# Edge lists written from the adjacency build, layer normalisation by a statistics instruction, and rows of counts copied out in three pieces

## The chip, the core and the metric

The kernel runs on one core of a Trainium2 chip. A core has TensorE (PE, matrix products into the eight banks of PSUM; PEld is its weight load), VectorE (DVE), ScalarE (ACT), GpSimd (POOL) and SyncE (SP), each with a queue of its own, and DMA engines that move data between SBUF and HBM. The engines run side by side and meet at semaphores. The metric is device time in microseconds (us); lower is better.

## The reference, cut to what matters

Four graph networks run one after another over 3125 nodes (128 features) and 50000 edges; each is added to its input and layer-normalised:

```python
x = _layernorm(x + graph_transformer_2_layers(x, ...), axis=-1)   # each layer ends in a layer norm with gain and shift
x = _layernorm(x + sage(x, src, dst, ...), axis=-1)
x = _layernorm(x + gated_graph_3_rounds(x, edge_index, ...), axis=-1)
x = _layernorm(x + gat_2_layers(x, edge_index, ...), axis=-1)

def _layernorm(x, axis=-1, eps=1e-05):
    m = jnp.mean(x, axis=axis, keepdims=True)
    v = jnp.var(x, axis=axis, keepdims=True)
    return (x - m) / jnp.sqrt(v + eps)
```

So there are six layer norms over 3125 x 128 values. The sage, gated-graph and second GAT layers sum over all edges. For them the kernel counts once how many edges run between each pair of nodes.

## The kernel before

Nodes stand in NT = 25 tiles of 128 (NP = 3200); X is an SBUF tile [128, 25, 128] in float32. Edges are bucketed by the tile of their target into T = 416 groups of 128, the *edge tiles*, sorted inside each. Every stage is a block: all engines meet at a barrier at its end. The program has no planner: order is the code's order on each engine, and semaphores written by hand.

Three stages matter here.

**The list loop** is the second half of `sort_tiles`. It writes two lists of one-hot matrices to HBM, 16 edge tiles at a time, alternating between two halves h = 0, 1 of its buffers (26 half-steps). For `order.gather`, TensorE spreads the targets over 128 columns (L596) and VectorE compares them with the partition's number into `ohb` (L575). For `order.scatter`, VectorE compares the same targets with a row of numbers into `ohs` (L578). SP sends both (L610, L613) and each buffer waits for its own last transfer (`s_w`, `s_ws`).

**The count loop** is `adjacency`. For each edge tile VectorE makes two float16 one-hots, `hot_d` (128 x 128, target, L1686) and `hot_s` (128 x 3200, source, L1687), in a ring of 4. TensorE multiplies them (L1704): 7 matmuls fill banks 0 to 6 of PSUM, which add up from tile to tile. At the last edge tile of each node tile ScalarE copies the running sum out in two pieces, banks 0 to 3 (L1719) and 4 to 6 (L1720), and SP stores a row (L1727). TensorE's next tile waits with its bank 0 for the first piece and with bank 4 for the second (`s_cum`). Every 16 edge tiles TensorE's sequencer takes a branch (L1695) and loads 16 tile numbers into registers (L1696).

**`layer_norm`** sums X (L797), scales the sum (L798), subtracts the mean (L799), squares on ScalarE (L813), sums again (L801), adds epsilon (L802), takes the root on ScalarE (L815), inverts it (L804) and multiplies (L805); the two in the transformer also apply gain and shift (L807, L808). `Chain.link` makes VectorE wait for the instruction just issued; `mark` only counts it, `settle` waits for all that were marked.

Of the kernel before, what the change touches and what calls it, by code (L numbers as in the profile page):

```python
# [14 lines left out]
ds = bass.ds  # L15
# [371 lines left out]
def sort_tiles(nc, k, order):  # L387
# [9 lines left out]
    with ExitStack() as ctx:  # L397
# [140 lines left out]
        s_wide, s_oh, s_w, s_ohs, s_ws = (pair_of(n) for n in ("s_wide", "s_oh", "s_w", "s_ohs", "s_ws"))  # L538
# [6 lines left out]
        ohs = sb("ohs", [P, 2, G2, P], BF16)  # L545
        with nc.Block() as block:
            @block.vector
            def _(dve):
# [53 lines left out]
            def _(sp):  # L602
                free(sp, *s_w, *s_ws, by=16)
# [3 lines left out]
                with sp.Fori(0, R2) as i:  # L607
                    for h in range(2):
# [12 lines left out]
class Kit:  # L621


    def __init__(self, nc, ctx, s):
# [17 lines left out]
        self.got = 0  # L642
        self.s_iota = ctx.enter_context(nc.semaphore("s_iota"))
# [137 lines left out]
def layer_norm(nc, k, name, x, gain=None, shift=None):  # L781

    s = k.s
    NT = s.NT
    with ExitStack() as ctx:
        sq = ctx.enter_context(nc.sbuf_tensor(f"{name}_sq", [P, NT, D], F32))
        m = ctx.enter_context(nc.sbuf_tensor(f"{name}_m", [P, NT], F32))
        v = ctx.enter_context(nc.sbuf_tensor(f"{name}_v", [P, NT], F32))
        r = ctx.enter_context(nc.sbuf_tensor(f"{name}_r", [P, NT], F32))
        s_d = ctx.enter_context(signal(nc, f"{name}_s_d"))  # L790
        s_x = ctx.enter_context(signal(nc, f"{name}_s_x"))
        s_a = ctx.enter_context(signal(nc, f"{name}_s_a"))
        with nc.Block() as block:
            @block.vector
            def _(dve):
                c = Chain(dve, s_d)
                c.link(dve.tensor_reduce(m[:, :], x[:, :, :], AX.X, ALU.add))  # L797
                c.link(dve.tensor_scalar(m[:, :], m[:, :], 1.0 / D, None, ALU.mult))  # L798
                dve.tensor_tensor(x[:, :, :], x[:, :, :], over_last(m[:, :], D), ALU.subtract).then_inc(s_x, 1)  # L799
                dve.wait_ge(s_a, 1)  # L800
                c.link(dve.tensor_reduce(v[:, :], sq[:, :, :], AX.X, ALU.add))  # L801
                dve.tensor_scalar(v[:, :], v[:, :], 1.0 / D, LN_EPS, ALU.mult, ALU.add).then_inc(s_x, 1)  # L802
                dve.wait_ge(s_a, 2)
                c.link(dve.reciprocal(r[:, :], r[:, :]))  # L804
                c.link(dve.tensor_tensor(x[:, :, :], x[:, :, :], over_last(r[:, :], D), ALU.mult))  # L805
                if gain is not None:
                    c.link(dve.tensor_tensor(x[:, :, :], x[:, :, :], over_mid(gain, NT), ALU.mult))  # L807
                    c.link(dve.tensor_tensor(x[:, :, :], x[:, :, :], over_mid(shift, NT), ALU.add))  # L808

            @block.scalar  # L810
            def _(act):
                act.wait_ge(s_x, 1)
                act.activation(sq[:, :, :], x[:, :, :], ACT.Square).then_inc(s_a, 1)  # L813
                act.wait_ge(s_x, 2)
                act.activation(r[:, :], v[:, :], ACT.Sqrt).then_inc(s_a, 1)  # L815
# [829 lines left out]
def adjacency(nc, k, order, counts):  # L1645
# [6 lines left out]
    half = 4 * 512  # L1652
    acc = flat(k.psum[:, :, :])
    with ExitStack() as ctx:
# [8 lines left out]
        hot_s = sb("hot_s", [P, RING, NP], F16)  # L1663
        hot_d = sb("hot_d", [P, RING, P], F16)
        zero = sb("zero", [P, 512], F16)
        cum = sb("cum", [P, 3, NP], F32)
        s_wide, s_hot, s_zero, s_tile, s_d = (sem(n) for n in ("s_wide", "s_hot", "s_zero", "s_tile", "s_d"))
        s_cum = [sem(f"s_cum{h}") for h in range(2)]
        s_st = [sem(f"s_st{h}") for h in range(3)]
        with nc.Block() as block:  # L1670
            @block.gpsimd
            def _(pool):
                pool.iota(wide[:, :], [[1, NP]], base=-(NP // 2), channel_multiplier=0,
                          allow_small_or_imprecise_dtypes=True).then_inc(s_wide, 1)

            @block.vector
            def _(dve):
# [4 lines left out]
                with dve.Fori(0, T // RING) as i:  # L1682
                    for q in range(RING):
                        t = ds(i * RING + q, 1)
                        dve.wait_ge(s_tile, i * RING + (q + 1))
                        dve.tensor_scalar(hot_d[:, q, :], k.iota16[:, 0:P], order.local[:, t], None, ALU.is_equal)  # L1686
                        dve.tensor_scalar(hot_s[:, q, :], wide[:, :], node[:, t], None, ALU.is_equal).then_inc(s_hot, 1)  # L1687
# [940 lines left out]
```

## Time and profile before

| | |
|---|---|
| time, median of 3 runs | 5465.73 us (5456.86 to 5473.19) |
| the profiled execution: time, and its span | 5457.64 us, 5455.8 us |
| busy share of the span: PE, PEld, DVE, ACT, POOL | 71%, 44%, 64%, 26%, 26% |
| granted TensorE clock, mean | 0.787 |
| list loop and its tail | 540 to 660 us |
| count loop | 660 to 1430 us |
| layer norms | six, at 2354.9, 3283.7, 3333.0, 3658.8, 4274.3 and 5428.4 us |

The span is the part of the execution that the trace covers, 1.8 us less than its time. Times in rows are from the span's start. A granted clock of 1 means TensorE's higher level, 2.4 GHz, and 0.5 its lower, 1.2 GHz. Shares of busy time are means over stages that have different limits, so a change in one stage is read from the rows of that stage.

### The profile page before, as it was taken

The page shows a single profiled execution, that of the slowest core. Times are in us where ns is not written, and L with a number is a line of the kernel's source. Part 1 is how long each engine was busy: PE and PEld are TensorE (multiplying, and loading weights), DVE is VectorE, ACT ScalarE, POOL GpSimd, SP SyncE. Part 2 cuts the span into 40 slices and gives each one's busy share as a digit, 9 for nine tenths or more (in the row PEclk, how much of TensorE's full clock was granted, in tenths as well). Part 3 has the DMA queues.
Part 4 walks back from the last instruction along what each step waited for, and adds up shares of the span by engine and source line. Part 5 has one row for each costly group of instructions (what it writes and reads, how often), then busy time and mean ns, then how long its engine had stood idle before and what let it go on. Part 6 is the DMA issues. An engine that isn't in the chain of part 4 may idle for free. (4 is left out here: it accounts for less than half of the span.)

```text
span 5455.8 us, 80566 instructions
## 1 busy us (share of the span) xinstructions
PE 3849.6 (71%) x20241; PEld 2390.5 (44%) x20242; DVE 3501.6 (64%) x6694; ACT 1414.4 (26%) x3187; POOL 1397.6 (26%) x1359
## 2 busy tenths in 40 slices
PE   2678588877696766669567664858999467773576
PEld 0335343333343655434456542434444345542465
DVE  8987976665564777665477756760110456667798
ACT  2530000111012333112233312320110245552355
POOL 0420000000004777100677700000000177771000
PEclk7985599998897676779676777979999766776777
DMA  0000400112226666203666614956556255552441
GB/s 5 0 0 6 196 12 36 56 77 84 72 85 225 182 184 183 52 13 137 203 183 185 182 22 133 320 163 249 196 210 241 66 166 161 158 160 58 146 121 48
DMA packets 339207, 678.53 MB, mean 124 GB/s; under 512 B 49532, under 2 KB 239997, under 8 KB 316541
## 3 DMA queue, kind: packets, MB, share of 16 engines
q1 hardware_dynamic: 279165, 512.31, 27.6%
q0 software_dynamic: 59904, 164.51, 11.2%
q8 instruction: 71, 1.16, 0.1%
q14 instruction: 67, 0.55, 0.0%
HBM read 509.90 MB, written 166.75 MB: 124 GB/s over the span
## 5 line engine op out<-in xcount | busy, mean ns | idle before, releaser
L1037 POOL DMA_INDIRECT g_e_got<-relation_table,g_e_idx x832 | 804.0, 966 | 722.8 <-issue 689.3
L1037 POOL DMA_INDIRECT ga_e_got<-gat_table,ga_e_idx x416 | 468.0, 1125 | 1318.4 <-ACT ga_e_idx L957 1192.3
L1704 PE MATMUL psum<-adj_hot_s,adj_hot_d 128*128 128x512 f16 (+1 forms) x2912 | 620.5, 376 | 137.1 <-issue 85.8
L1137 PE MATMUL psum<-g_e_wtd,g_e_hot 128*128 128x136 f32 x1664 | 538.1, 427 | 95.8 <-DVE g_e_wtd L1295 89.9
L1704 PEld LDWEIGHTS psum<-adj_hot_s,adj_hot_d 128*128 128x128 f16 x2912 | 276.7, 102 | 481.5 <-issue 155.7
L1137 PE MATMUL psum<-ga_e_wtd,ga_e_hot 128*128 128x260 f32 x832 | 387.6, 595 | 117.5 <-DVE ga_e_wtd L1295 117.2
L1687 DVE TENSOR_SCALAR adj_hot_s<-adj_wide,adj_node 128x3200 f16<-128x3200 f16 x416 | 435.7, 1047 | 0.0
L1137 PEld LDWEIGHTS psum<-g_e_wtd,g_e_hot 128*128 128x128 f32 x1664 | 370.6, 279 | 121.0 <-DVE g_acc L1308 57.5
L1089 PE MATMUL psum<-g_q,g_e_hot_q 128*128 x2496 | 379.6, 276 | 61.9 <-DVE g_e_prod L1176 42.5
L1958 PE MATMUL psum<-ggn_adj_buf,ggn_M 128*128 128x512 f32 (+1 forms) x1050 | 403.7, 547 | 2.5 <-PEq L653 2.5
L1089 PEld LDWEIGHTS psum<-g_q,g_e_hot_q 128*128 128x128 bf16 x2496 | 285.8, 126 | 118.5 <-issue 67.6
L963 ACT ACTIVATE g_e_msg<-g_e_got 128x512 f32<-128x512 f32 x208 | 131.1, 630 | 697.1 <-DVE g_e_wtd L1295 634.2
L1176 DVE TENSOR_TENSOR g_e_prod<-g_e_got,psum 128x512 f32<-128x512 f32 x208 | 142.9, 687 | 231.9 <-DMA g_e_got<-relation_table,g_e_idx 231.2
L1958 PEld LDWEIGHTS psum<-ggn_adj_buf,ggn_M 128*128 128x128 f32 x1050 | 188.1, 190 | 218.1 <-issue 218.1
L2402 PE MATMUL psum<-gat_h,gd_w 128*128 128x129 f32 x1250 | 217.4, 338 | 85.0 <-DVE gd_w L2322 81.6
L1468 PE MATMUL psum<-g_p_xm,g_p_w 128*128 128x512 f32 (+1 forms) x672 | 262.8, 554 | 8.6 <-DVE g_p_xm L1528 8.6
L1686 DVE TENSOR_SCALAR adj_hot_d<-iota,by_dst_local 128x128 f16<-128x128 f16 x416 | 105.9, 255 | 251.1 <-PE psum L1704 202.0
L1308 DVE TENSOR_TENSOR g_acc<-g_acc,psum 128x136 f32 x832 | 241.5, 290 | 33.5 <-DVE g_acc L1308 27.3
L1973 DVE COPY ggn_a_t<-psum 128x512 f32<-128x512 f32 x9 | 6.2, 692 | 400.0 <-PE psum L1958 400.0
L1719 ACT ACTIVATE adj_cum<-psum 128x2048 f32<-128x2048 f32 x25 | 46.9, 1877 | 829.3 <-PE psum L1704 829.3
L1452 POOL MEMSET g_acc<- 128x3400 f32 x2 | 5.9, 2932 | 949.8 <-POOLq L1385 785.8
L2402 PEld LDWEIGHTS psum<-gat_h,gd_w 128*128 128x128 f32 x1250 | 195.0, 242 | 107.5 <-DVE gd_w L2322 105.9
(477 smaller groups left out, 7116.5 us busy)
## 6 DMA issues: line engine op xcount, KB each, us to landing
ggn_adj_buf<-adjacency_t SPq DMA_DIRECT2D x75, 1600.0 KB, 7.3
relation_table<-g_p_out SPq DMA_DIRECT2D x50, 1024.0 KB, 3.9
adjacency<-adj_cum SPq DMA_DIRECT2D x25, 1600.0 KB, 5.2
gd_ring<-adjacency_t SPq DMA_DIRECT2D x125, 320.0 KB, 3.0
g_e_hot_q<-by_dst_gather SPq DMA_DIRECT2D x208, 128.0 KB, 2.6
g_e_hot<-by_dst_scatter SPq DMA_DIRECT2D x52, 512.0 KB, 4.3
g_e_hot_p<-by_dst_gather SPq DMA_DIRECT2D x208, 128.0 KB
nb_cum<-adjacency SPq DMA_DIRECT2D x25, 1024.0 KB
```

Of the source, the lines that this page charges most:

```text
L963: act.activation(msg[:, b, q, :, :], got[:, q, :, lo:hi], ACT.Copy).then_inc(s_kept[q], 1)
L1037: pool.indirect_dma_start(got[:, q, u, :], None, table[:, :], bass.IndirectOffsetOnAxis(ap=idx[:, q, u:u + 1], axis=0)).then_inc(s_got[q], 16)
L1089: last = pe.matmul(k.psum[:, Q_BANK + q % 2, u * qw:(u + 1) * qw], hot_q[:, q, u * P:(u + 1) * P], queries[:, part, ds(tile_of * qw, qw)], ...
L1137: pe.matmul(k.psum[:, SUM_BANK + u, 0:FW], hot[:, b, q * GRP + u, :], wtd[:, q, u, :], start=True, stop=True).then_inc(s_sum[u], 1)
L1176: dve.tensor_tensor(pr, got[:, q, :, 0:D], ps, ALU.mult).then_inc(s_used[q], 1)
L1308: dve.tensor_tensor(to, to, k.psum[:, SUM_BANK + u, 0:FW], ALU.add).then_inc(s_acc[u], 1)
L1468: last = pe.matmul(k.psum[:, b, 0:m], w[:, which, t, :], xm[:, i % 2, at:at + m], start=t == 0, stop=t == types - 1)
L1686: dve.tensor_scalar(hot_d[:, q, :], k.iota16[:, 0:P], order.local[:, t], None, ALU.is_equal)
L1687: dve.tensor_scalar(hot_s[:, q, :], wide[:, :], node[:, t], None, ALU.is_equal).then_inc(s_hot, 1)
L1704: last = pe.matmul(k.psum[:, b, 0:n], hot_d[:, q, :], hot_s[:, q, at:at + n], start=False, stop=False, skip_group_check=True)
L1958: pe.matmul(k.psum[:, b, 0:n], M[:, j, :], stream.buf[:, q, at:at + n], start=j == 0, stop=j == NT - 1).then_inc(stream.s_used, 1)
L2402: last = pe.matmul(k.psum[:, 2 * (b % 2) + u // 3, (u % 3) * C:(u % 3 + 1) * C], w[:, g % BUF, u * P:(u + 1) * P], h[:, t, 2:D + 3], start ...
```

## The change

In the list loop the `ohs` compare, its buffers, its semaphores and its transfer are gone. In the count loop both one-hots become bfloat16 (`wide`, which they are compared with, stays float16). `hot_d` grows from a ring of 4 to two halves of 16, and GpSimd sends each half to `order.scatter`; VectorE waits for a half's last transfer (`s_list`) before it fills the half again. VectorE's loop body grows from 4 to 32 edge tiles, with the first 32 written out ahead of it; TensorE's grows from 16 to 32, still with 16 tile numbers loaded at a time. ScalarE copies a row of counts out in three pieces, banks 0 to 1, 2 to 3 and 4 to 6, each as soon as the last tile's matmuls have passed those banks (`s_part`), and TensorE's next tile waits for each. In `layer_norm`, 25 statistics instructions give mean and variance; after that VectorE normalises the 13 even node tiles and ScalarE the 12 odd ones.

```diff
@@ sort_tiles
-                        dve.wait_ge(s_ws[h], i * 16 + 16)
-                        dve.tensor_tensor(ohs[:, h, :, :], over_mid(k.iota[:, :], G2),
-                                          over_last(order.local[:, ds(i * (2 * G2) + h * G2, G2)], P),
-                                          ALU.is_equal).then_inc(s_ohs[h], 1)
...
-                        sp.wait_ge(s_ohs[h], i + 1)
-                        sp.dma_start(order.scatter[:, ds(i * (2 * G2 * P) + h * (G2 * P), G2 * P)],
-                                     flat(ohs[:, h, :, :])).then_inc(s_ws[h], 16)
@@ layer_norm, VectorE
-                c.link(dve.tensor_reduce(m[:, :], x[:, :, :], AX.X, ALU.add))
-                c.link(dve.tensor_scalar(m[:, :], m[:, :], 1.0 / D, None, ALU.mult))
-                dve.tensor_tensor(x[:, :, :], x[:, :, :], over_last(m[:, :], D), ALU.subtract).then_inc(s_x, 1)
-                dve.wait_ge(s_a, 1)
-                c.link(dve.tensor_reduce(v[:, :], sq[:, :, :], AX.X, ALU.add))
-                dve.tensor_scalar(v[:, :], v[:, :], 1.0 / D, LN_EPS, ALU.mult, ALU.add).then_inc(s_x, 1)
-                dve.wait_ge(s_a, 2)
-                c.link(dve.reciprocal(r[:, :], r[:, :]))
-                c.link(dve.tensor_tensor(x[:, :, :], x[:, :, :], over_last(r[:, :], D), ALU.mult))
+                for t in range(NT):
+                    c.mark(dve.bn_stats(stats[:, t, :], x[:, t, :]))
+                c.settle()
+                even, odd = stats[:, :, 1], stats[:, :, 4]
+                c.mark(dve.tensor_tensor(gap[:, :], even, odd, ALU.subtract))
+                c.mark(dve.tensor_tensor(v[:, :], stats[:, :, 2], stats[:, :, 5], ALU.add))
+                c.mark(dve.tensor_tensor(m[:, :], even, odd, ALU.add))
+                c.settle()
+                c.link(dve.tensor_tensor(gap[:, :], gap[:, :], gap[:, :], ALU.mult))
+                c.link(dve.scalar_tensor_tensor(v[:, :], gap[:, :], D / 4.0, v[:, :], ALU.mult, ALU.add))
+                dve.tensor_scalar(v[:, :], v[:, :], 1.0 / D, LN_EPS, ALU.mult, ALU.add).then_inc(s_var, 1)
+                c.mark(dve.tensor_scalar(m[:, :], m[:, :], 0.5, None, ALU.mult))
+                dve.wait_ge(s_root, 1)
+                c.mark(dve.reciprocal(r[:, :], r[:, :]))
+                c.settle()
+                dve.scalar_tensor_tensor(back[:, :], m[:, :], -1.0, r[:, :], ALU.mult, ALU.mult).then_inc(s_back, 1)
+                for t in range(0, NT, 2):
+                    c.mark(dve.tensor_scalar(x[:, t, :], x[:, t, :], m[:, t:t + 1], r[:, t:t + 1], ALU.subtract, ALU.mult))
@@ layer_norm, ScalarE
-                act.activation(sq[:, :, :], x[:, :, :], ACT.Square).then_inc(s_a, 1)
...
+                act.wait_ge(s_back, 1)
+                for t in range(1, NT, 2):
+                    last = act.activation(x[:, t, :], x[:, t, :], ACT.Identity, bias=back[:, t:t + 1], scale=r[:, t:t + 1])
+                last.then_inc(s_norm, 1)
@@ adjacency
+    cuts = ((0, 2), (2, 4), (4, 7))
-        hot_s = sb("hot_s", [P, RING, NP], F16)
-        hot_d = sb("hot_d", [P, RING, P], F16)
+        hot_s = sb("hot_s", [P, RING, NP], BF16)
+        hot_d = sb("hot_d", [P, 2, BATCH, P], BF16)
...
+                with pool.Fori(0, T // (2 * BATCH)) as i:
+                    for h in range(2):
+                        pool.wait_ge(s_hot, i * (2 * BATCH) + (h + 1) * BATCH)
+                        pool.dma_start(order.scatter[:, ds(i * (2 * BATCH * P) + h * (BATCH * P), BATCH * P)],
+                                       flat(hot_d[:, h, :, :])).then_inc(s_list[h], 16)
...
+                            if u == 0 and not first:
+                                dve.wait_ge(s_list[h], i * 16)
...
-                            if b in (0, 4):
-                                pe.wait_ge(s_cum[b // 4], node_tile[u] + 1)
+                                for piece, (lo, _) in enumerate(cuts):
+                                    if b == lo:
+                                        pe.wait_ge(s_cum[piece], node_tile[u] + 1)
...
+                                for piece, (_, hi) in enumerate(cuts[:-1]):
+                                    if b == hi - 1:
+                                        last.then_inc(s_part[piece], 1)
```

On VectorE, this is one round of the list loop (two half-steps) before; `st_` is the stage's prefix, and the bracket names the semaphores that an instruction waits for:

```order
L574 ISA [waits st_s_wide0]
L575 TENSOR_SCALAR st_ohb<-psum,iota_p 128x2048 [waits st_s_w0]
L578 ISA [waits st_s_ws0]
L578 TENSOR_TENSOR st_ohs<-iota,by_dst_local 128x2048
L575 TENSOR_SCALAR st_ohb<-psum,iota_p 128x2048 [waits st_s_w1,st_s_wide1]
L578 ISA [waits st_s_ws1]
L578 TENSOR_TENSOR st_ohs<-iota,by_dst_local 128x2048
L571 REGISTER_ALU
L571 COMPARE_AND_BRANCH
```

and this is the same round of the changed kernel (its L574 is the old L575):

```order
L573 ISA [waits st_s_wide0]
L574 TENSOR_SCALAR st_ohb<-psum,iota_p 128x2048 [waits st_s_w0]
L574 TENSOR_SCALAR st_ohb<-psum,iota_p 128x2048 [waits st_s_w1,st_s_wide1]
L570 REGISTER_ALU
L570 COMPARE_AND_BRANCH
```

The two `ohs` compares and their waits are gone; each `ohb` compare now follows the one before it directly.

On TensorE, this is the head of a batch and its first edge tile in the count loop before (`adj_` is the stage's prefix; `adj_s_cum0` is the first piece):

```order
L1696 TENSOR_LOAD by_dst_tile
L1696 ISA x32
L1700 REGISTER_ALU
L1703 REGISTER_ALU [waits adj_s_hot]
L1704 MATMUL psum<-adj_hot_s,adj_hot_d 128x512 [waits adj_s_cum0]
L1704 MATMUL psum<-adj_hot_s,adj_hot_d 128x512 x3
L1704 MATMUL psum<-adj_hot_s,adj_hot_d 128x512 [waits adj_s_cum1]
L1704 MATMUL psum<-adj_hot_s,adj_hot_d 128x512
L1704 MATMUL psum<-adj_hot_s,adj_hot_d 128x128
```

and the same of the changed kernel:

```order
L1718 TENSOR_LOAD by_dst_tile
L1718 ISA x32
L1722 REGISTER_ALU
L1726 REGISTER_ALU [waits adj_s_hot]
L1727 MATMUL psum<-adj_hot_s,adj_hot_d 128x512 [waits adj_s_cum0]
L1727 MATMUL psum<-adj_hot_s,adj_hot_d 128x512
L1727 MATMUL psum<-adj_hot_s,adj_hot_d 128x512 [waits adj_s_cum1]
L1727 MATMUL psum<-adj_hot_s,adj_hot_d 128x512
L1727 MATMUL psum<-adj_hot_s,adj_hot_d 128x512 [waits adj_s_cum2]
L1727 MATMUL psum<-adj_hot_s,adj_hot_d 128x512
L1727 MATMUL psum<-adj_hot_s,adj_hot_d 128x128
```

The load of tile numbers is the same; a third wait stands before bank 2. On ScalarE, this is one copy of a row before (`by_dst_first` holds where a node tile begins), and the start of the next:

```order
L1713 TENSOR_LOAD by_dst_first
L1713 ISA x2
L1714 REGISTER_ALU
L1719 ACTIVATE adj_cum<-psum 128x2048 [waits adj_s_tile]
L1720 ACTIVATE adj_cum<-psum 128x1152
```

and of the changed kernel:

```order
L1738 TENSOR_LOAD by_dst_first
L1738 ISA x2
L1743 REGISTER_ALU
L1744 ACTIVATE adj_cum<-psum 128x1024 [waits adj_s_part0]
L1744 ACTIVATE adj_cum<-psum 128x1024 [waits adj_s_part1]
L1744 ACTIVATE adj_cum<-psum 128x1152 [waits adj_s_tile]
```

Only the third piece now waits for the whole tile.

## Rows read from the trace of the kernel before

**Rows 1.** Windows of the count loop: stretch, us, busy time by engine, PEclk, DMA share, GB/s.

```profile
685.00:785.00 100.00, 88.50 (x440) 40.96 (x439) 76.03 (x125) 0.00 (x0) 0.00 (x0) 0.97 0.00 0
785.00:1420.00 635.00, 512.56 (x2388) 227.18 (x2387) 412.20 (x678) 69.57 (x48) 0.00 (x0) 0.91 0.15 62
```

**Rows 2.** Timeline, list loop: start, us, engine, line, operation, tiles, count [idle before].

```profile
638.92 2.35 DVE L575 TENSOR_SCALAR st_ohb<-psum,iota_p 128x2048 bf16<-128x2048 f32 x1
641.18 2.29 DVE L578 TENSOR_TENSOR st_ohs<-iota,by_dst_local 128x2048 bf16<-128x2048 f32 x1
...
641.41 2.20 PE L596 MATMUL psum<-st_ident,st_node 128*128 128x128 f16 x16 [2.25 <-DVE st_ohb L575]
641.43 0.34 SPq L610 DMA_DIRECT2D by_dst_gather<-st_ohb  x1
```

**Rows 3.** Line L575: count, ns min/median/max, first and last start in us.

```profile
L575 DVE TENSOR_SCALAR st_ohb<-psum,iota_p x26: 2346/2348/2354, 540.8 to 652.3; 128x2048 bf16<-128x2048 f32 x26
```

**Rows 4.** DMA issues: tiles, engine, count, KB each, median us from issue to landing.

```profile
by_dst_gather<-st_ohb SPq DMA_DIRECT2D x26, 512.0 KB, 2.6
```

**Rows 5.** Timeline of VectorE at the start of the count loop.

```profile
666.35 0.25 DVE L1686 TENSOR_SCALAR adj_hot_d<-iota,by_dst_local 128x128 f16<-128x128 f16 x1
...
667.47 0.25 DVE L1686 TENSOR_SCALAR adj_hot_d<-iota,by_dst_local 128x128 f16<-128x128 f16 x1
...
674.97 0.26 DVE L1686 TENSOR_SCALAR adj_hot_d<-iota,by_dst_local 128x128 f16<-128x128 f16 x1
...
676.32 0.25 DVE L1686 TENSOR_SCALAR adj_hot_d<-iota,by_dst_local 128x128 f16<-128x128 f16 x1
```

**Rows 6.** TensorE's waits between 660 and 1430 us: us in total, times, longest us.

```profile
PE psum L1704 <- issue: 85.8, 24, 6.7
PE psum L1704 <- ACT adj_cum L1719: 48.1, 24, 2.8
```

**Rows 7.** Line L1695 on TensorE's sequencer: ns min/median/max, first and last start.

```profile
L1695 PEldq COMPARE_BRANCH  x26: 76/208/211, 687.6 to 1417.9; - x26
```

**Rows 8.** Timeline of TensorE and ScalarE at the first copy of a row of counts.

```profile
795.90 1.52 PE L1704 MATMUL psum<-adj_hot_s,adj_hot_d 128*128 128x512 f16 x7 [2.85 <-issue]
797.46 1.88 ACT L1719 ACTIVATE adj_cum<-psum 128x2048 f32<-128x2048 f32 x1 [274.92 <-PE psum L1704]
799.23 1.12 ACT L1720 ACTIVATE adj_cum<-psum 128x1152 f32<-128x1152 f32 x1
799.39 6.81 PE L1704 MATMUL psum<-adj_hot_s,adj_hot_d 128*128 128x512 f16 x33 [1.97 <-ACT adj_cum L1719]
```

**Rows 9.** Groups by line: operation, tiles, count | busy us, mean ns | idle before.

```profile
L1547 DVE CAST g_q<-g_p_x_t 128x1600 bf16<-128x1600 f32 x4 | 3.9, 983 | 0.0
L1037 POOL DMA_INDIRECT g_e_got<-relation_table,g_e_idx x832 | 804.0, 966 | 722.8 <-issue 689.3 <-ACT g_e_idx L957 32.0 <-ACT g_e_msg L963 1.5
```

**Rows 10.** Tile bd_oh_t, of an earlier stage: ns min/median/max, first and last start.

```profile
L317 DVE TENSOR_SCALAR bd_oh_t<-iota,bd_tcol x400: 312/317/1105, 118.3 to 351.0; 125x416 f16<-125x416 f16 x134
```

**Rows 11.** Timeline of ScalarE in that stage.

```profile
200.24 1.28 ACT L355 ACTIVATE bd_put<-bd_oh_p,bd_U 125x128 f16<-125x128 f16 x4 [1.06 <-issue]
```

**Rows 12.** Timeline of VectorE and ScalarE through the last layer norm.

```profile
5426.53 0.87 DVE L2332 SCALAR_TENSOR_TENSOR X<-psum,gd_part,X 128x128 f32<-128x128 f32 x3
...
5428.44 3.49 DVE L797 TENSOR_REDUCE gat_ln_m<-X 128x25 f32<-128x3200 f32 x1 [0.32 <-PEq L2264]
5431.96 0.18 DVE L798 TENSOR_SCALAR gat_ln_m<-gat_ln_m 128x25 f32<-128x25 f32 x1
5432.17 3.49 DVE L799 TENSOR_TENSOR X<-X,gat_ln_m 128x3200 f32<-128x3200 f32 x1
...
5442.34 0.23 ACT L815 ACTIVATE gat_ln_r<-gat_ln_v 128x25 f32<-128x25 f32 x1 [2.47 <-DVE gat_ln_v L802]
5442.60 0.32 DVE L804 RECIPROCAL gat_ln_r<-gat_ln_r 128x25 f32<-128x25 f32 x1 [0.29 <-ACT gat_ln_r L815]
5442.95 3.49 DVE L805 TENSOR_TENSOR X<-X,gat_ln_r 128x3200 f32<-128x3200 f32 x1
```

More of the change, by code:

```diff
@@ L642, in __init__ @@
         self.got = 0
+        self.s_list = [ctx.enter_context(nc.semaphore(f"s_list{h}")) for h in range(2)]
         self.s_iota = ctx.enter_context(nc.semaphore("s_iota"))
@@ L785, in layer_norm @@
     with ExitStack() as ctx:
[L786 to L792, printed above, removed]
+        stats = ctx.enter_context(nc.sbuf_tensor(f"{name}_stats", [P, NT, 6], F32))
+        m, gap, v, r, back = (ctx.enter_context(nc.sbuf_tensor(f"{name}_{n}", [P, NT], F32))
+                              for n in ("m", "gap", "v", "r", "back"))
+        s_d, s_var, s_root, s_back, s_norm = (ctx.enter_context(signal(nc, f"{name}_{n}"))
+                                              for n in ("s_d", "s_var", "s_root", "s_back", "s_norm"))
         with nc.Block() as block:
@@ L1651, in adjacency @@
     parts = columns_of(NP)
-    half = 4 * 512
+    cuts = ((0, 2), (2, 4), (4, 7))
     acc = flat(k.psum[:, :, :])
@@ L1681, in _, with compare @@
                 dve.wait_ge(s_wide, 1)
[L1682 to L1687, printed above, removed]
+                def compare(i, first):
+                    for h in range(2):
+                        for u in range(BATCH):
+                            t = ds(i * (2 * BATCH) + (h * BATCH + u), 1)
+                            if u == 0 and not first:
+                                dve.wait_ge(s_list[h], i * 16)
+                            dve.wait_ge(s_tile, i * (2 * BATCH) + (h * BATCH + u + 1))
+                            dve.tensor_scalar(hot_d[:, h, u, :], k.iota16[:, 0:P], order.local[:, t], None, ALU.is_equal)
+                            dve.tensor_scalar(hot_s[:, u % RING, :], wide[:, :], node[:, t], None, ALU.is_equal)\
+                                .then_inc(s_hot, 1)
+                compare(0, True)
+                with dve.Fori(1, T // (2 * BATCH)) as i:
+                    compare(i, False)
             @block.tensor
             def _(pe):
-                free(pe, s_tile, by=RING)
+                free(pe, s_tile, *s_part, by=RING)
                 pe.wait_ge(s_zero, 1)
@@ L1711, in _ @@
                 for j in range(NT):
-                    if j < NT - 1:
-                        end = act.value_load(order.first[0:1, j + 1:j + 2], min_val=0, max_val=T)
-                        act.wait_ge(s_tile, end + RING)
-                    else:
-                        act.wait_ge(s_tile, T + RING)
+                    end = T if j == NT - 1 else act.value_load(order.first[0:1, j + 1:j + 2], min_val=0, max_val=T)
                     if j >= 3:
                         act.wait_ge(s_st[j % 3], 16 * (j // 3))
-                    act.activation(cum[:, j % 3, 0:half], acc[:, 0:half], ACT.Copy).then_inc(s_cum[0], 1)
-                    act.activation(cum[:, j % 3, half:NP], acc[:, half:NP], ACT.Copy).then_inc(s_cum[1], 1)
+                    for h, (lo, hi) in enumerate(cuts):
+                        at = slice(lo * 512, min(hi * 512, NP))
+                        act.wait_ge((s_part + [s_tile])[h], end + RING)
+                        act.activation(cum[:, j % 3, at], acc[:, at], ACT.Copy).then_inc(s_cum[h], 1)
             @block.sync
@@ L1724, in _ @@
                 for j in range(NT):
-                    for h in range(2):
+                    for h in range(len(cuts)):
                         sp.wait_ge(s_cum[h], j + 2)
```

42 lines of the change are left out of this document (23 added, 19 removed).

## The prediction

> **What bounds the kernel now.** The program is a row of blocks with a barrier behind each, so each stage is read by itself and the savings add up. I looked at busy time by window first, then at the waits and the timeline inside the three stages that change.
>
> In the list loop the timeline shows VectorE without a pause: the `ohb` compare, then 2.26 us later the `ohs` compare. TensorE is idle 2.25 us before its group of 16 matmuls, and SP sends in between [rows 2]. 25 half-steps from 540.8 to 652.3 us are 4.46 us each [rows 3]. VectorE is the bound.
>
> In the count loop it is TensorE. Left to itself VectorE starts a new pair of one-hots every 1.12 us (666.35 to 667.47), but soon every 1.35 us (674.97 to 676.32), the pace of TensorE's seven matmuls [rows 5]. Beyond that TensorE waits 85.8 us in 24 pauses for "issue" and 48.1 us in 24 for ScalarE's copy [rows 6]. The "issue" pauses stand once per 16 edge tiles, where the sequencer takes its branch [rows 7] and loads tile numbers. The third loss is the clock: 0.97 of full while there are no copies (685 to 785 us), 0.91 from then on [rows 1].
>
> A layer norm is one chain: four passes of 3.49 us over X on VectorE, the square on ScalarE between them, and small steps; the last runs from 5428.44 to 5442.95 + 3.49 = 5446.44, so 18.0 us [rows 12].
>
> **The list loop.** It loses 26 compares. What is late next? A half's compare can start again when TensorE has refilled its banks and when its transfer has landed. TensorE: compare 2.35, matmuls 0.14 later (641.27 to 641.41), 2.20 long, hand-over about 0.05: 4.75 us [rows 2]. Transfer: compare 2.35, issue 0.16 later, landing 2.6 [rows 4], hand-over 0.1: 5.2 us. VectorE needs 2 x 2.26 = 4.5 us for both halves. So the transfer sets the round of two half-steps at 5.2 us, 2.6 each: 25 x (4.46 - 2.6) = 46.5 us. The tail loses an `ohs` compare: before, 2.26 + 2.29 us of VectorE, now 2.35 and SP's 0.16: 2.1 us. Together **48.6 us**; 57 if VectorE stays the bound (25 x 2.2 + 2), 43 if a landing takes 3.0.
>
> **The count loop, copies.** Before: the last tile of a row starts at 795.90 and needs 1.35, so TensorE could go on at 797.25; it does at 799.39, after 2.14 us. Its bank 4 could follow at 800.25 and ScalarE's second piece ends at 800.35: 0.1 more [rows 8]. After: let the last tile start at 0; a bank takes 0.216. Banks 0 and 1 are through at 0.43, and ScalarE starts 0.2 later (it starts at 797.46 for a tile through at 797.25). A piece of 1024 columns costs 1.02 us (interpolated between 1.88 for 2048 and 1.12 for 1152); the next starts 0.1 before it ends, as 799.23 does before 799.34. So the pieces end at 1.65, 2.55 and 3.55. TensorE reaches bank 0 at 1.35 and waits to 1.70, bank 2 at 2.13 and waits to 2.60, bank 4 at 3.03 and waits to 3.60: 0.35 + 0.47 + 0.57 = 1.4 us instead of 2.24. 24 times 0.84 is **20 us**. The last copy ends 1.8 us earlier, since only its third piece is left when the last tile is through: **1.8**. Bounds: if each hand-over takes 0.2 more, 6; if none takes any time (0.35 less), 28.
>
> **Branch.** 13 of 26 are gone, each 0.21 us [rows 7] and about 0.15 of register work with it: **4.7 us**, at most 6, at least 0. The register loads stay, so most of the 85.8 us stays.
>
> **Clock.** From 0.97 to 0.91 the share of time at the lower level rises from 6% to 18% of 635 us [rows 1]. That is 114 us, of which TensorE is busy 0.81; half is lost, 46 us. If only the early share stayed, two thirds would return, 31 us. The pauses that come with copies become shorter and split, but don't go: I take **20 us**, between 0 and 31.
>
> **bfloat16 and GpSimd's transfers.** VectorE's pair has 0.23 us to spare per tile and leads by up to four tiles, so I cost both at nothing, with this cover. No row has a float16 to bfloat16 compare. The nearest are the present one, 3200 in 1.05 us, and a cast from float32 to bfloat16, 1600 in 0.98 us [rows 5, 9]; I take the first, since both tiles still hold 2-byte values. [...]
>
> A GpSimd instruction does hold such a compare: L317 takes 0.32 us, but up to 1.11 beside GpSimd's work [rows 10]. GpSimd's only DMAs here cost it 0.97 us each [rows 9]. 26 holds of about 1 us end inside VectorE's lead of four tiles, 5.4 us. The Trainium skill (SBUF — State Buffer, Who interferes with whom) tells of the other direction, which speaks against this change: GpSimd shares a port pair with VectorE's two-port modes, and a DMA that it issues waits for its descriptors while such compares run. No row here shows that. By the row, GpSimd holds VectorE and the sum stays; by the page, VectorE holds GpSimd, and the sum rises by what the second rival works out.
>
> **Layer norm.** No row has the statistics instruction. 128 elements in a single pass come every 0.26 us ((0.87 - 0.35) / 2 for L2332) [rows 12]; I take that: 25 x 0.26 + 0.1 = 6.6 us. At twice that it would be 13.1; at two elements per cycle 5. Then three small steps in a row 0.45, three linked ones at 0.21 (5431.96 to 5432.17), the root 0.26, the inverse 0.35, `back` 0.21 [rows 12]: 8.5 us. The table load is not on this way: ScalarE is idle at the start. Then ScalarE normalises 12 tiles. With one pointer operand four such take 1.28 us, 0.39 for one and 0.30 from one to the next [rows 11]; these have two. I take 0.46 and 0.37, 4.5 us (3.7 to 5.5). VectorE's 13 need at most 13 x 0.26 = 3.4 and hide behind them. 8.5 + 4.5 + 0.1 = 13.1, so 4.9 us less, six times: **29 us**. Gain and shift stay.
>
> **Sum.** 48.6 + 20 + 1.8 + 4.7 + 20 + 29.4 = 124.5. From the profiled execution's 5457.6 us that is **5333 us**. The median of the three runs is 8 us above the profiled one, inside their own spread of 16; a difference under 0.3% (16 us) can't be told from none.
>
> **Rivals.**
> - *The bfloat16 compare slows, and VectorE becomes the bound.* This is the one that can end above the old time. The rest saves about 78 us outside the count loop, so the total is back at the start when that loop gains 78 us, to some 832 for 416 tiles: at 2.0 us per pair. At two elements per cycle (the cast: about 0.15 + 3200 x 0.52 ns) a pair takes 1.95 us, the loop 811 instead of 754, the total 5437. At one per cycle (3.49 us for 3200 [rows 12]) a pair takes 3.6, the loop 1500, the total some 6125. For it: a type changes. Against: both stay 2-byte.
> - *GpSimd's transfers come late and VectorE waits for them.* GpSimd has 16 tiles, at least 21 us, for a transfer. If it only got through when VectorE stands still, VectorE would wait 1.0 + 2.6 us and then need 1.1 for a pair; TensorE has 5.4 us in hand. So nothing, or with a landing of 4.3 us about 1.5 us, 24 times: 5333 to 5370. For it: VectorE is busy 1.25 of each 1.35 us. Against: it needs a wait on GpSimd longer than those 16 tiles. The page of the Trainium skill named above would have it so.
> - *The statistics instruction takes two passes.* 6.5 us more in each norm, which then loses 1.6: 5372.
> - *The copies shorten nothing that counts,* because the clock stays where it is: 5353.
>
> **Chances.** The forecast, with its terms off by their bounds (and the clock, which is inside them), 0.77; late transfers 0.08; two passes 0.08; a compare at half rate 0.05; at a quarter 0.02. The terms' bounds reach from 43 + 6 + 2 + 0 + 0 + 10 to 57 + 28 + 2 + 6 + 31 + 38 us saved, 5295 to 5397; that all err to one side is unlikely. I give 5290 to 5385, which takes in the late transfers and the two passes, and leaves out the slow compares and the far ends. Faster is what the first three cases hold, 0.93. The compare at half rate lies 0.4% under the old time, so its 0.05 is shared: same 0.03, slower 0.02, and with the quarter rate slower 0.04.
>
> **What would show it.** The list loop's `ohb` compares 2.6 us apart, each behind a landing. In the count loop, hot_s still 1.05 us; TensorE's wait for copies three short ones, about 34 us in all; "issue" near 81; the clock above 0.93. Statistics at 0.26 us each; a norm of 13 us that ends on ScalarE. I am wrong if hot_s takes longer than 1.3 us, if VectorE waits on the list's semaphore for more than 5 us, or if the statistics take 0.4 us or more.

## The result, and the profile after

The changed kernel takes 5329.98 us (median of 4 runs, 5323.85 to 5333.61). The kernel before takes 5461.3 us on the same chip, so the ratio is 0.9756, 95% interval 0.9735 to 0.9776: 124 us less in the profiled executions (spans 5455.8 and 5331.9 us). The forecast was 5333. It is right in total, but two terms were wrong by some 10 us each in opposite directions, and that they cancel is luck.

The list loop answers to [rows 2 to 4]. These are its timeline (start, us, engine, line, operation; in brackets the idle time before and what ended it), its line (count: ns min/median/max, first and last start) and its transfer (count, KB each, median us from issue to landing):

```profile
561.39 2.21 PE L591 MATMUL psum<-st_ident,st_node 128*128 128x128 f16 x16 [0.32 <-DVE st_ohb L574]
561.54 2.35 DVE L574 TENSOR_SCALAR st_ohb<-psum,iota_p 128x2048 bf16<-128x2048 f32 x1 [0.29 <-DMA by_dst_gather<-st_ohb]
564.16 2.35 DVE L574 TENSOR_SCALAR st_ohb<-psum,iota_p 128x2048 bf16<-128x2048 f32 x1 [0.28 <-DMA by_dst_gather<-st_ohb]
```

```profile
L574 DVE TENSOR_SCALAR st_ohb<-psum,iota_p x26: 2340/2350/2353, 540.9 to 606.2; 128x2048 bf16<-128x2048 f32 x26
by_dst_gather<-st_ohb SPq DMA_DIRECT2D x26, 512.0 KB, 2.6
```

A half-step takes (606.2 - 540.9) / 25 = 2.61 us, and each compare starts behind a landing, as forecast. The count loop's first matmul starts at 618.7 instead of 666.9: 48.2 us. These are the matmuls of that loop before and after (first and last start), and the compare that makes `hot_s` after:

```profile
L1704 PE MATMUL psum<-adj_hot_s,adj_hot_d x2912: 218/379/635, 666.9 to 1421.1; 128*128 128x512 f16 x168, 128*128 128x128 f16 x27
L1727 PE MATMUL psum<-adj_hot_s,adj_hot_d x2912: 219/379/634, 618.7 to 1339.1; 128*128 128x512 bf16 x168, 128*128 128x128 bf16 x27
L1703 DVE TENSOR_SCALAR adj_hot_s<-adj_wide,adj_node x416: 1044/1046/1054, 616.6 to 1334.2; 128x3200 bf16<-128x3200 f16 x139
```

Windows of the count loop, ahead of the copies and with them (columns as in [rows 1]):

```profile
640.00:740.00 100.00, 89.17 (x451) 41.59 (x450) 78.08 (x129) 0.00 (x0) 3.35 (x4) 0.98 0.06 22
740.00:1335.00 595.00, 498.91 (x2340) 218.26 (x2339) 406.61 (x669) 71.09 (x72) 15.89 (x20) 0.93 0.20 85
```

TensorE's waits there, against [rows 6] ("issue" is time in which the engine waited for nothing that the profile shows):

```profile
PE psum L1727 <- issue: 89.5, 26, 6.6
PE psum L1727 <- ACT adj_cum L1744: 20.7, 67, 0.4
```

And the first copy of a row, against [rows 8]:

```profile
744.30 1.52 PE L1727 MATMUL psum<-adj_hot_s,adj_hot_d 128*128 128x512 bf16 x7 [2.47 <-issue]
744.94 2.96 ACT L1744 ACTIVATE adj_cum<-psum 128x1024 f32<-128x1024 f32 x3 [222.32 <-PE psum L1727]
...
746.02 0.61 PE L1727 MATMUL psum<-adj_hot_s,adj_hot_d 128*128 128x512 bf16 x2 [0.20 <-ACT adj_cum L1744]
...
746.94 0.61 PE L1727 MATMUL psum<-adj_hot_s,adj_hot_d 128*128 128x512 bf16 x2 [0.31 <-ACT adj_cum L1744]
...
747.96 4.23 PE L1727 MATMUL psum<-adj_hot_s,adj_hot_d 128*128 128x512 bf16 x21 [0.42 <-ACT adj_cum L1744]
```

By starts, as the forecast reckoned: the last tile starts at 744.30, so bank 0 could follow at 745.65 and does at 746.02, 0.37 later; bank 2 is 0.48 late, bank 4 0.58. The forecast had 0.35, 0.47 and 0.57. (The idle times in brackets are smaller, since each is counted from the modelled end of a matmul.) The compares kept their rate, and VectorE never waits for the list's semaphore.

The last layer norm answers to [rows 12]:

```profile
5311.21 4.93 DVE L789 BATCH_NORM_STATS2 gat_ln_stats<-X 128x6 f32<-128x128 f32 x25 [0.32 <-PEq L2288]
5316.18 0.20 DVE L792 TENSOR_TENSOR gat_ln_gap<-gat_ln_stats 128x25 f32<-128x25 f32 x1
...
5317.29 0.23 ACT L815 ACTIVATE gat_ln_r<-gat_ln_v 128x25 f32<-128x25 f32 x1 [4.83 <-DVE gat_ln_v L798]
5317.55 0.32 DVE L801 RECIPROCAL gat_ln_r<-gat_ln_r 128x25 f32<-128x25 f32 x1 [0.21 <-ACT gat_ln_r L815]
...
5318.00 3.42 DVE L805 TENSOR_SCALAR X<-X,gat_ln_m,gat_ln_r 128x128 f32<-128x128 f32 x13
5318.12 4.73 ACT L818 ACTIVATE X<-X,gat_ln_back,gat_ln_r 128x128 f32<-128x128 f32 x12 [0.60 <-DVE gat_ln_back L803]
```

It takes 11.64 us (5311.21 to 5322.85) where it took 18.0, and ends on ScalarE.

Where the 123.9 us of the spans came from, by starts and ends in the two traces:

| part | forecast | measured |
|---|---|---|
| list loop | 48.6 | 48.2 |
| count loop, first to last matmul, 754.2 to 720.3 us | 44.7 | 33.9 |
| last copy | 1.8 | 0.8 |
| six layer norms, 6.4 us each | 29.4 | 38 |
| everything else | 0 | 3 |

### The profile page after: what moved, and what is told of

Its sections match the earlier page's. It is cut to its first block and busy times, and to the rows that moved or that the text cites. A ratio compares the mean times of both kernels' runs of the same rounds, so it can differ in the third digit from the quotient of the medians.

```text
span 5331.9 us, 80609 instructions
## 1 busy us (share of the span) xinstructions
PE 3841.2 (72%) x20241; PEld 2389.8 (45%) x20242; DVE 3417.0 (64%) x6908; ACT 1427.5 (27%) x3278; POOL 1410.2 (26%) x1385
## 5 line engine op out<-in xcount | busy, mean ns | idle before, releaser
L1041 POOL DMA_INDIRECT ga_e_got<-gat_table,ga_e_idx x416 | 454.7, 1093 | 1297.2 <-ACT ga_e_idx L961 1170.7
L1727 PE MATMUL psum<-adj_hot_s,adj_hot_d 128*128 128x512 bf16 (+1 forms) x2912 | 613.6, 371 | 110.2 <-issue 89.5
L1141 PE MATMUL psum<-g_e_wtd,g_e_hot 128*128 128x136 f32 x1664 | 549.9, 433 | 93.3 <-DVE g_e_wtd L1299 92.1
L1727 PEld LDWEIGHTS psum<-adj_hot_s,adj_hot_d 128*128 128x128 bf16 x2912 | 271.6, 101 | 452.9 <-issue 144.1
L1703 DVE TENSOR_SCALAR adj_hot_s<-adj_wide,adj_node 128x3200 bf16<-128x3200 f16 x416 | 435.4, 1047 | 0.2 <-issue 0.2
L1744 ACT ACTIVATE adj_cum<-psum 128x1024 f32<-128x1024 f32 (+1 forms) x75 | 74.1, 1060 | 744.8 <-PE psum L1727 744.8
L1702 DVE TENSOR_SCALAR adj_hot_d<-iota,by_dst_local 128x128 bf16<-128x128 f16 x416 | 105.6, 254 | 216.8 <-PE psum L1727 167.3
L1141 PEld LDWEIGHTS psum<-ga_e_wtd,ga_e_hot 128*128 128x128 f32 x832 | 176.8, 261 | 130.6 <-issue 105.3
```

Source lines behind the costliest of these rows:

```text
L1041: pool.indirect_dma_start(got[:, q, u, :], None, table[:, :], bass.IndirectOffsetOnAxis(ap=idx[:, q, u:u + 1], axis=0)).then_inc(s_got[q], 16)
L1141: pe.matmul(k.psum[:, SUM_BANK + u, 0:FW], hot[:, b, q * GRP + u, :], wtd[:, q, u, :], start=True, stop=True).then_inc(s_sum[u], 1)
L1702: dve.tensor_scalar(hot_d[:, h, u, :], k.iota16[:, 0:P], order.local[:, t], None, ALU.is_equal)
L1703: dve.tensor_scalar(hot_s[:, u % RING, :], wide[:, :], node[:, t], None, ALU.is_equal)\
L1727: last = pe.matmul(k.psum[:, b, 0:n], hot_d[:, h, u, :], hot_s[:, u % RING, at:at + n], start=False, stop=False, skip_group_check=True)
```

## Experiments

All ratios are to the kernel before, run beside. Each edit is against the changed kernel, unless said otherwise.

**One part at a time.** First only the list: the new `adjacency`, with two pieces, and the layer norm of before.

```diff
-    cuts = ((0, 2), (2, 4), (4, 7))
+    cuts = ((0, 4), (4, 7))
...
+                    act.wait_ge(s_tile, end + RING)
...
-                        act.wait_ge((s_part + [s_tile])[h], end + RING)
```

> Only the list is moved (with it the bfloat16 one-hots, GpSimd's transfers and the loop of 32 edge tiles); layer norms and copies in two pieces as before. If the terms add up as the trace of the changed kernel has them: 48 us from the list loop and 3 to 5 from the 13 branches, so 51 to 53 us faster than before (0.990 to 0.991), with the copies' wait back at about 2.1 us each. If the moved list costs the count loop something that the shorter copies hide in the changed kernel (a slower compare, VectorE held by GpSimd's transfers): the first matmul of the count loop 48 us earlier, but less than 45 us of the total.

Measured: 5412.94 us, 0.9909 (0.9893 to 0.9925), some 50 us faster. The first matmul starts at 618.8, and the count loop takes 749.0 us instead of 754.2, with the clock low for the same 116 us of it. So the moved list costs the count loop nothing that shows. Of the 5.2 us, 3.0 are seen at the branches: 13 heads of batches have none any more, eight of these stand clear of a row's store, and there the pause is 0.37 us shorter. The rest is not traced to them: single pauses beside a store changed by up to 3 us, some shorter and some longer.

Second, the kernel before with the new `layer_norm` alone:

```diff
@@ before
-                c.link(dve.tensor_reduce(m[:, :], x[:, :, :], AX.X, ALU.add))
...
+                for t in range(NT):
+                    c.mark(dve.bn_stats(stats[:, t, :], x[:, t, :]))
...
```

> Only the layer norm is new. By the trace of the changed kernel, whose last norm takes 11.6 us where it took 18.0, 6 times 6.3: 38 us faster than before (0.993). By the prediction's own term (statistics 0.26 us apart, norm 13.1 us) 29 us (0.9946). If something of it is given back behind the block (a table load on ScalarE that the next stage waits for, gain and shift later): under 25 us.

Measured: 5422.69 us, 0.9926 (0.9912 to 0.9940), 40 us faster (33 to 48). The term was 38, not 29.

Third, the changed kernel with two pieces behind the whole tile (the first diff, with the new layer norm):

> The changed kernel with two pieces, both behind the whole tile, as before. By the terms: 24 waits longer by 0.83 us, 20 us; the last copy 1.8 us later; and the clock, if it is the pieces that bring it back, 12 us: about 34 us slower than the changed kernel, clock in the count loop back at 0.91 to 0.92. If the clock's gain belongs to the other edits (fewer branches, bfloat16): about 22 us slower, clock at 0.93. If the pieces save nothing because TensorE waits elsewhere instead: under 8 us.

Measured: 5373.45 us, 0.9833 (0.9820 to 0.9847), 43 us slower than the changed kernel by the medians and 36 in the profiled executions, where the count loop takes 756.8 us instead of 720.3, 36.5 us more. That is some 20 by the copies and some 15 by the clock, which is at 0.90 where it was 0.93 (its matmuls, and windows as above):

```profile
L1726 PE MATMUL psum<-adj_hot_s,adj_hot_d x2860: 219/379/634, 618.7 to 1375.5; 128*128 128x512 bf16 x161, 128*128 128x128 bf16 x30
640.00:740.00 100.00, 88.74 (x435) 41.33 (x441) 76.57 (x127) 0.00 (x0) 2.70 (x4) 0.97 0.05 21
740.00:1370.00 630.00, 510.75 (x2299) 225.93 (x2339) 406.81 (x669) 69.59 (x48) 16.54 (x21) 0.90 0.19 80
```

So the clock's gain belongs to the pieces: it is low for 116 to 133 us of the loop in the four traces with two pieces (before, list alone, norm alone, this one) and for 96 us in the one with three. Its size can't be read closely, since the first kernel of this group runs the same count loop in 749.0 us with the clock low for 116 us, this one in 756.8 with 133.

**What the pause at a batch is.** The largest loss that was left is "issue" (89.5 us), and of the 20 falls of the granted clock from 1 to 0.5 in this loop 19 lie inside a pause at a batch's head or at most 1.2 us behind it; none comes with a copy. (Before, 13 of 24 came with such a pause and 11 with a copy's of 2.1 us.) TensorE's sequencer shows what it is. These are its rows for the line that loads the tile numbers (count: ns min/median/max):

```profile
L1718 PEldq FUSED_REGOPS  x429: 42/146/165, 613.9 to 1315.5; - x143
L1718 PEldq SEQ_ASSERT  x416: 18/18/32, 614.1 to 1315.7; - x139
L1718 PEldq TENSOR_LOAD <-by_dst_tile x26: 1102/1107/3842, 612.6 to 1309.6; - x26
```

One load takes 1.1 us, and after it 16 pairs of register work follow 0.28 us apart, 5.6 us in all; the pause is 2.6 to 3.0 us, so matmuls that were queued ahead hide some 3 us. Loading four at a time tests this:

```diff
+    RING, BATCH, LOAD = 4, 16, 4
...
                         for u in range(BATCH):
+                            if u % LOAD == 0:
+                                _, node_tile = nc.values_load_multi_w_load_instructions(
+                                    order.tile[0:1, ds(i * (2 * BATCH) + (h * BATCH + u), LOAD)],
+                                    engines=(mybir.EngineType.PE,), min_val=0, max_val=NT - 1)
...
-                                        pe.wait_ge(s_cum[piece], node_tile[u] + 1)
+                                        pe.wait_ge(s_cum[piece], node_tile[u % LOAD] + 1)
```

> The changed kernel, but TensorE's sequencer loads the tile numbers 4 at a time instead of 16 (104 loads instead of 26). Theory: the pause of 2.6 to 3.0 us is the sequencer's own work (a load of 1.1 us and 16 times 0.28 of register work, 5.6 us) less some 3 us of matmuls that are queued ahead; with 4 numbers the work is 2.2 us and lies inside that cover, so the pauses of 90 us fall to 20 or less, and the clock rises a little: 65 to 95 us faster than the changed kernel. Rival: each load drains the queue, and costs a pause whatever it loads; 104 pauses of over 1.5 us are 60 us or more slower. Second rival: the pause is the fetching of code or the wait for VectorE, and stays: within 10 us.

Measured: 5218.35 us, 0.9552 (0.9540 to 0.9565), 112 us faster than the changed kernel; the count loop takes 609.3 us. Its matmuls, its loads, its waits and windows:

```profile
L1728 PE MATMUL psum<-adj_hot_s,adj_hot_d x2860: 219/379/634, 617.8 to 1227.1; 128*128 128x512 bf16 x161, 128*128 128x128 bf16 x30
L1720 PEldq TENSOR_LOAD <-by_dst_tile x104: 330/335/912, 612.6 to 1218.5; - x104
PE psum L1728 <- ACT adj_cum L1745: 22.9, 72, 0.6
PE psum L1728 <- issue: 8.1, 7, 1.2
```

```profile
640.00:740.00 100.00, 98.60 (x503) 46.65 (x511) 88.77 (x146) 2.96 (x3) 3.36 (x4) 1.00 0.10 40
740.00:1225.00 485.00, 452.21 (x2244) 204.54 (x2284) 395.65 (x650) 68.14 (x69) 16.30 (x21) 1.00 0.24 99
```

The pauses are gone, and the clock stays at its higher level. My 65 to 95 us fell short by the clock, which gave back all that it had cost. The rival, a pause for every load, is out: 104 loads cost less than 26. So is the second, by which the pauses would have stayed. Eight at a time (LOAD = 8) asks how far the cover, the time of the matmuls queued ahead, reaches:

> Tile numbers loaded 8 at a time. A load of 4 took 0.335 us and one of 16 1.1, so one of 8 about 0.59; with 8 times 0.28 that is 2.8 us of sequencer work, at the edge of the cover of some 3 us that 16 showed (5.6 less 2.6). Expected: pauses of 0 to 0.3 us at the 52 heads where nothing else comes together, up to 15 us in all, and a total within 20 us of the kernel with 4. If the cover were only what a load of 4 needs (1.5 us), pauses of 1.3 us, some 65 us in all.

Measured: 5246.94 us in one run, the count loop 637.1 us, 28 us longer than with four. "issue" grows to 16.4 us, waits for VectorE's compare to 11.0 (3.0 with four), and the clock is at 0.98 from 740 to 1250 us:

```profile
PE psum L1728 <- issue: 16.4, 7, 2.6
PE psum L1728 <- DVE adj_hot_s L1703: 11.0, 12, 2.4
```

So eight lie at the edge, and there the clock charges as well; my 20 us were too few.

**The copies without those pauses.** Four numbers, and two pieces as in the first diff:

> As the kernel that loads four numbers at a time, but the rows of counts leave in two pieces behind the whole tile, as before. Here no pause at a batch's head blurs the copies. If a copy's pause costs only its own length: 24 times 0.73 us more (2.13 for 0.36 + 0.47 + 0.58) and 2.4 for the second piece, and 1.8 at the end, 22 us slower than with three pieces, the clock still at 1.0 in the count loop. If single pauses of 2.1 us are enough to bring the clock down, as the pauses of 2.6 to 3.0 us at the batches were seen to precede its falls: the clock at 0.95 or less, and 35 us slower or more.

Measured: 5253.05 us, 0.9614 (0.9601 to 0.9627), 35 us slower than with three pieces; the count loop 638.9 us, 29.6 more, the clock at 0.97 between 740 and 1250 us (1.00 with three):

```profile
740.00:1250.00 510.00, 455.74 (x2225) 207.98 (x2263) 393.54 (x647) 66.66 (x46) 15.60 (x20) 0.97 0.23 94
```

It lies between the two theories. Some 20 of the 29.6 are the waits, and the other 10 fit the clock: it fell seven times, each time within 1.2 us behind a copy's pause of 2.1 us, and was low for 27 us. With three pauses of 0.4 to 0.6 us in place of each it never fell in this loop.

**GpSimd's transfers with a quarter of the cover.** Four numbers, and `hot_d` in halves of 4:

```diff
-        hot_d = sb("hot_d", [P, 2, BATCH, P], BF16)
+        hot_d = sb("hot_d", [P, 2, LOAD, P], BF16)
...
+                    for g in range(2 * BATCH // LOAD):
+                        pool.wait_ge(s_hot, i * (2 * BATCH) + (g + 1) * LOAD)
...
-                            if u == 0 and not first:
-                                dve.wait_ge(s_list[h], i * 16)
+                            if u % LOAD == 0 and not (first and g < 2):
+                                dve.wait_ge(s_list[g % 2], i * (BATCH // LOAD * 16) + g // 2 * 16)
```

> As the kernel that loads four numbers at a time, but hot_d has halves of 4 edge tiles instead of 16, and GpSimd sends 104 transfers of a quarter of the size; VectorE's wait for a landing now has 5.4 us of cover instead of 21.6. By the trace of the changed kernel (GpSimd's issue 0.5 to 0.9 us, landing 2.9 to 7.4, typically 4.1, for 512 KB) the sum is near 5 us and stays under that cover save beside a row's store: 0 to 10 us slower. If GpSimd only gets its transfer out when VectorE stands still (the rival of the prediction): VectorE waits at each half, over 1.0 us each, 100 us slower or more.

Measured: 5219.1 us, 0.9551 (0.9538 to 0.9564), as with halves of 16, and VectorE waits for no landing (128 KB take 2.3 us from issue). The rival of late transfers is out, by a wide margin: a quarter of the cover, 5.4 us, was enough.

```profile
by_dst_scatter<-adj_hot_d POOLq DMA_DIRECT2D x104, 128.0 KB, 2.3
```

**Two small improvements that at first did not show.** Four `ohb` buffers, so that no compare waits for a landing, and 15 tiles of the norm on VectorE, 10 on ScalarE, both on top of four numbers:

```diff
+        s_w = [sem(f"s_w{q}") for q in range(4)]
...
-        ohb = sb("ohb", [P, 2, G2, P], BF16)
+        ohb = sb("ohb", [P, 4, G2, P], BF16)
...
+    MINE = 15
-                for t in range(0, NT, 2):
+                for t in range(0, MINE):
...
-                for t in range(1, NT, 2):
+                for t in range(MINE, NT):
```

> Four numbers at a time, and two small things that the trace of the changed kernel shows: ohb in four buffers instead of two, so that a compare waits no more for a landing (a half-step 2.61 us, bound by VectorE 2.35 and TensorE 4.75 for two: 2.38, 25 times 0.23, 6 us), and the layer norm split 15 tiles to VectorE and 10 to ScalarE, so that they end together (ScalarE's 4.7 us become 3.95, six times, 4.5 us). Together 10 us faster than the kernel with four numbers, about 5207. Rival: the transfers are bound by their own rate (512 KB in 2.6 us), and a half-step stays at 2.6 with any number of buffers: 4.5 us.

Measured: 5221.81 us, 0.9556 (0.9542 to 0.9569), no faster than 5218.35. Both gains are there: half-steps of 2.39 us and a first matmul 5.6 us earlier, a last norm of 10.86 us. They were lost in the first GAT layer, whose code no edit touches: from the end of the fifth norm to the start of the last 1139.4 us pass, with four numbers alone 1121.7. GpSimd's 416 gathers there need 596 us instead of 580 (kernel with four numbers first, then this one):

```profile
L1041 POOL DMA_INDIRECT ga_e_got<-gat_table,ga_e_idx x416: 942/946/1994, 4118.2 to 4698.0; - x139
```

```profile
L1056 POOL DMA_INDIRECT ga_e_got<-gat_table,ga_e_idx x416: 940/946/1987, 4107.6 to 4703.2; - x139
```

Most gathers take 0.95 us, but 70 of them, and 85 in the second kernel, take more than 1.1 and up to 2. The timeline of the changed kernel shows why:

```profile
4498.60 0.95 POOL L1041 DMA_INDIRECT ga_e_got<-gat_table,ga_e_idx  x1 [0.30 <-issue]
4499.77 1.23 DVE L1299 TENSOR_TENSOR ga_e_wtd<-ga_e_msg,ga_e_wtd 128x1024 f32<-128x1024 f32 x1 [1.83 <-ACT ga_e_wtd L1011]
4499.85 1.96 POOL L1041 DMA_INDIRECT ga_e_got<-gat_table,ga_e_idx  x1 [0.30 <-issue]
```

A gather that starts while VectorE runs a product of two SBUF tiles ends 0.8 us after that product's end, or later where its own 0.95 us last longer. Counted over four traces (before, changed, four numbers with four buffers, all three), every gather that is long starts inside such a product: 82 of 82, 70 of 70, 69 of 69, 85 of 85. What decides how often the two meet? The kernels seen so far with the same semaphore numbers in that stage had the same count but for one (69 or 70), so I tried that. First all three improvements, the two extra semaphores taken from outside the rotation; then four numbers, with two semaphores drawn that nothing uses:

```diff
@@ numbers kept, against the kernel with all three
-        s_w = [sem(f"s_w{q}") for q in range(4)]
+        s_w = pair_of("s_w") + k.s_more
...
+        self.s_more = [ctx.enter_context(nc.semaphore(f"s_more{h}")) for h in range(2)]
@@ two spare, against four numbers
+        spare = pair_of("s_spare")
```

> The kernel with all three improvements again, but the two extra semaphores of its four ohb buffers are taken from outside the rotation from which every stage draws its semaphores, so that all later stages have the same semaphore numbers as in the kernel with four numbers. That kernel needed 580 us for the gathers of the first GAT layer (70 of 416 gathers take 1.8 us instead of 0.95), the one with all three 596 us (85 of 416), though nothing in that stage differs but the numbers. Theory: the numbers (or what goes with them) decide how many gathers are long; then 70 long ones, 580 us, and the gains of list loop and norms show: 8 to 11 us faster than with four numbers, about 5208. Rival: the slower gathers come from the other edits (times, code of VectorE and SyncE, tiles of the norm): 85 long ones again and 5222.

> The kernel with four numbers, and two semaphores that nothing uses, drawn from the rotation in the stage of the list loop; every later stage gets the numbers that it has in the kernel with all three improvements. No instruction that does work is changed. Theory: 85 long gathers instead of 70 in the first GAT layer, and 14 to 18 us slower than with four numbers, about 5234. Rival: nothing changes, 70 long ones, within 5 us of 5218.

Measured: 5221.39 us (85 long gathers with the numbers kept) and 5218.50 us (67 with them changed), the reverse of what the theory of the numbers says. It falls. Then each improvement alone, on top of four numbers:

> The kernel with four numbers, and of the two small improvements only the norm's split (15 tiles to VectorE, 10 to ScalarE): six times 0.78 us, 4.7 us faster, 5214. The gathers of the first GAT layer are long where GpSimd starts one while VectorE's product of 1.22 us runs (all 70 and all 85 long ones stand beside one); which gathers these are is a matter of how the two fall together. If the split, which ends right before that stage, is what moves them, 85 long ones and 15 us slower: 5228.

> The kernel with four numbers, and of the two small improvements only the four ohb buffers: 5.6 us faster, 5213, with 70 long gathers. If it is this edit, 3500 us ahead of the GAT stage, that moves the gathers: 85 long ones and 5228.

Measured: with the norm's split 5227.05 us, 0.9563 (0.9550 to 0.9576), 84 long gathers; with the four buffers 5210.31 us, 0.9530 (0.9517 to 0.9543), 69. So the split wins 4.7 us in six norms and loses 17 behind the fifth; the buffers win their 6 us:

```profile
L584 DVE TENSOR_SCALAR st_ohb<-psum,iota_p x26: 2340/2350/2352, 540.8 to 600.4; 128x2048 bf16<-128x2048 f32 x26
```

The last has the lowest median of all, 120 us below the changed kernel. Why the split goes with more long gathers stays open: the kernel before with the new norm alone has the unsplit order and 84 long ones all the same.

## Why the prediction was right, and where it was not

- **List loop, 48.6:** 48.2. The step "the transfer sets the round at 5.2 us" held, and with four buffers the half-step fell to 2.39, near the 2.37 that TensorE's 4.75 allows: the landing was the bound.
- **Copies, 20:** the three waits were 0.37, 0.48 and 0.58 us for 0.35, 0.47 and 0.57. Against 2.14 + 0.1 before, 24 times 0.81 is 19.4. Right.
- **Last copy, 1.8:** 0.8 (the store's issue 3.0 us behind the last matmul's end before, 2.2 after). The step "only its third piece is left" was wrong by its own numbers: ScalarE is still at the first pieces, 1.35 + 0.2 + 2.9 = 4.4 us before, 3.55 after.
- **Branch, 4.7:** the price held, the sum did not. A missing branch shortens a pause by 0.37 us, for 0.36 forecast, but only at eight of the 13 heads, 3.0 us. The other five stand beside a row's store, where the load of tile numbers takes 1.5 to 3.8 us; with two heads that kept their branch and stand there too, they take 38.8 us before and 39.1 after. So the pauses at the heads (between starts) fell from 92.9 to 90.3 us.
- **Clock, 20:** mis-sized. What is left of the count loop's 33.9 is some 12; the time at the low level fell from 116 to 96 us, which at the forecast's own price (busy 0.81, half lost) is 8. The copies' pauses bring no fall any more, as the step had it. But the pauses at the batches stayed, and 19 falls come with them instead of 13: what the copies gave back, the heads took in part. Four numbers at a time brought back the rest.
- **bfloat16 and transfers, 0:** right in size. `hot_s` takes 1.046 us. But of "GpSimd holds VectorE" the opposite is seen: the compare keeps its time, and GpSimd's transfer ends just behind it, in 0.88 us here and in 0.53 where no compare runs.

```profile
662.84 1.04 DVE L1703 TENSOR_SCALAR adj_hot_s<-adj_wide,adj_node 128x3200 bf16<-128x3200 f16 x1
663.12 0.88 POOL L1684 DMA_DIRECT2D by_dst_scatter<-adj_hot_d  x1 [23.54 <-DVE adj_hot_s L1703]
...
1335.87 0.53 POOL L1684 DMA_DIRECT2D by_dst_scatter<-adj_hot_d  x1 [29.71 <-DVE adj_hot_s L1703]
```

  The prediction set row against page, but both show one thing: the instruction that starts later is held. In the stage of [rows 10] all 100 slow compares start 0.15 to 0.19 us after GpSimd's instruction and end 0.12 us behind it, while 199 compares that start before it keep their 0.32 us. Here the transfer starts later, typically 0.34 us into a compare, and ends 0.12 us behind that. The page that the prediction weighed (the Trainium skill, SBUF — State Buffer, Who interferes with whom) has it so, by order of issue and in both directions. It says, too, that a VectorE instruction with two inputs in SBUF contends with a GpSimd instruction that reads SBUF, and the gathers above, whose indices lie in SBUF, agree, with 0.95 us that become up to 2. It adds that a `tensor_tensor`, as the product is, did not stall a DMA; these gathers are stalled, and whether at their indices or at their descriptors no run here separates. What the hold costs the count loop is 0.3 us per transfer, under a cover of 21 us.
- **Layer norms, 29.4:** 38, mis-sized. Statistics come every 0.193 us, not 0.26 (25 in 4.93 us instead of 6.6). ScalarE's part was 4.73 for 4.5.
- **Everything else, 0:** the GAT stage came out 14 us shorter, with 70 long gathers for 82, and others some 11 us longer, 9 of them between the last copy and the second norm. That this nets to 3 is luck: the forecast had no term for it, and why the count of long gathers moved, or where the 11 come from, was not found.

## What to carry to other kernels

Read an "issue" pause in the sequencer's own rows: here a load of registers in batches of 4 hid under queued matmuls, one of 16 stopped TensorE, and the clock fell with the stops. A pause costs its own length and what the clock takes; make it short before making it rarer. And when a gain fails to show in the total, compare stage by stage: it may be lost in one that nobody touched, where two engines meet at other moments.

## What the runs showed of the hardware

A statistics instruction of 128 float32 elements takes 0.28 us, and one follows another every 0.193. A load of 16 register values took 1.1 us on TensorE's sequencer and one of 4 took 0.33, with 0.28 us more for each value behind it; beside the store of a row of 1.6 MB a load of 16 took up to 3.8 us. VectorE's product of two SBUF tiles (1.22 us) holds a gather of GpSimd that starts in it until 0.8 us after its end. VectorE's one-hot compare holds a direct transfer's issue that starts in it for 0.3 us, and loses nothing itself; a compare that starts within a product of GpSimd's ends 0.12 us behind that, after 1.1 us instead of 0.32.
